# A new order of one attention turn on all five engines of a cross-attention and mixture-of-experts kernel

## The diff under test

All engines' turns are put in a new order. TensorE begins a turn with transposed scores, turns x2's norm after the query, and ends it with the last three mixes. VectorE does the second norm ahead of the maxima, spreads the routing's four small steps between the maxima, has the residual and its statistics apart from each other, and does its first weight split last. ScalarE, GpSimd and the DMA queue follow the new order. Some explicit waits of TensorE are dropped or moved into the mix, where another wait already holds or a later place serves. Helpers (`norm1`, `routed`, `output_normed`, `residual`, `negated`, `second_turned`) are cut into parts with the same instructions. The tail after the last turn calls the parts in the old order. No instruction that computes is added or taken out.

```diff
--- before.py
+++ after.py
@@ -471,10 +471,10 @@
                     read_q(i + 3)
                 if b2 is not None:
                     store(b2)
+                if i < NT - 1:
+                    read_m(i + 1)
                 if f2 is not None:
                     write_q(f2)
-                if i < NT - 1:
-                    read_m(i + 1)
                 for u in weight_units(i + 1):
                     load_w(u)
                 if i == 2:
@@ -564,10 +564,10 @@
 
             def chosen(t):
                 pool.wait_ge(s.oh_d, t + 1)
+                wait(pool, s.cum_d, t)
                 wait(pool, s.rk_ps, t)
                 pool.tensor_tensor(sel[:], oh[:, 0, :], oh[:, 1, :], ALU.add).then_inc(s.sel_d, 1)
                 pool.wait_ge(s.sel_d, t + 1)
-                wait(pool, s.cum_d, t)
                 pool.tensor_tensor(cum[:, (t + 1) % 2, :], cum[:, t % 2, :], sel[:], ALU.add).then_inc(s.cum_d, 1)
 
             def tail_of(t, q):
@@ -596,16 +596,16 @@
                 f1, f2, sc, mt, b1, b2 = stages(i)
                 if b2 is not None and b2 > 0:
                     dispatch(b2 - 1, (b2 - 1) % 2)
-                if b2 is not None:
-                    rows_lo(b2, b2 % 2)
-                    least(b2)
-                    chosen(b2)
                 if f1 is not None:
                     rstd1(f1)
                 if b2 is not None:
-                    tail_of(b2, b2 % 2)
+                    least(b2)
+                    chosen(b2)
+                    rows_lo(b2, b2 % 2)
                 if b1 is not None:
                     rstd2(b1)
+                if b2 is not None:
+                    tail_of(b2, b2 % 2)
                 if i == 1:
                     pad_ids()
 
@@ -676,30 +678,33 @@
                 units = weight_units(i)
                 if f2 is not None and f2 > 0:
                     turned(f2)
+                if mt is not None:
+                    exps(mt, 0)
                 if b1 is not None:
                     output_out(b1)
-                if f2 is not None and f2 > 0:
-                    query(f2)
                 if b2 is not None:
                     second_turned(b2)
                 if mt is not None:
-                    exps(mt, 0)
                     exps(mt, 1)
+                if b2 is not None:
+                    rows_hi(b2)
+                if f2 is not None and f2 > 0:
+                    query(f2)
+                if mt is not None:
+                    exps(mt, 2)
+                    exps(mt, 3)
                 if b1 is not None:
                     output_turned(b1)
-                if mt is not None:
-                    exps(mt, 2)
-                if b2 is not None:
-                    routing_exp(b2)
                 for u in units[0:1]:
                     split_w_hi(u)
                 if mt is not None:
-                    exps(mt, 3)
                     exps(mt, 4)
                 if f1 is not None:
                     normed1(f1)
                 for u in units[1:2]:
                     split_w_hi(u)
+                if b2 is not None:
+                    routing_exp(b2)
 
             def output_out(t):
                 act.wait_ge(s.pv_d, 4 * t + 4)
...
@@ -897,34 +912,51 @@
                 dve.tensor_reduce(mx[:, first:first + n], ps[:, (NG * t + g) % 3, 0:n * KW].rearrange("p (h k) -> p h k", h=n)[:, :, 0:NK],
                                   AX.X, ALU.max).then_inc(s.mx_d, 1)
 
+            ov = o_ps.rearrange("p (h d) -> p h d", h=H)
+
+            def shares(t):
+                dve.wait_ge(s.otr_ps, t + 1)
+                dve.reciprocal(rec[:], ov[:, :, DH]).then_inc(s.rec_d, 1)
+
             def output_normed(t):
-                dve.wait_ge(s.otr_ps, t + 1)
-                ov = o_ps.rearrange("p (h d) -> p h d", h=H)
-                dve.reciprocal(rec[:], ov[:, :, DH]).then_inc(s.rec_d, 1)
                 dve.wait_ge(s.rec_d, t + 1)
                 wait(dve, s.oT_ps, t)
                 dve.tensor_tensor(o32[:].rearrange("p (h d) -> p h d", h=H), ov[:, :, 0:DH],
...
@@ -1016,6 +1048,8 @@
                 dve.wait_ge(s.mx_d, NG * (t + 1))
                 dve.tensor_scalar(nb16[:, 0:H].rearrange("q (h n) -> q h n", h=2), mx[:].rearrange("q (n h) -> q h n", h=2), -1.0 / S_SCORE, None,
                                   ALU.mult).then_inc(s.nb_d, 1)
+
+            def bounds_turned(t):
                 dve.wait_ge(s.nb_d, t + 1)
                 wait(dve, S[f"md_w{t % 2}"], 16 * (t // 2))
                 dve.transpose(nbT[:, t % 2, :], nb16[:]).then_inc(s.nbT_d, 1)
@@ -1025,43 +1059,57 @@
                 units, earlier = weight_units(i), weight_units(i - 1)
                 if b2 is not None and b2 > 0:
                     positions(b2 - 1)
+                if b2 is not None:
+                    normed2(b2)
                 if sc is not None:
                     maxima(sc, 0)
                     maxima(sc, 1)
-                if b2 is not None:
-                    normed2(b2)
-                if sc is not None:
-                    maxima(sc, 2)
-                if f2 is not None and f2 > 0:
-                    query_lo(f2)
+                if f1 is not None:
+                    stats1(f1)
                 if i == NT - 1:
                     split_w_lo(earlier[1])
                 if i == NT - 2:
                     full_blocks()
                 if b1 is not None:
+                    shares(b1)
+                if f1 is not None:
+                    aggregated1(f1)
+                if b1 is not None:
                     output_normed(b1)
+                if sc is not None:
+                    maxima(sc, 2)
                 if b2 is not None:
-                    routed(b2)
+                    logits_out(b2)
+                if sc is not None:
+                    maxima(sc, 3)
+                if b2 is not None:
+                    largest(b2)
+                if f2 is not None and f2 > 0:
+                    query_lo(f2)
+                if b2 is not None:
+                    places(b2)
+                if sc is not None:
+                    maxima(sc, 4)
+                if b2 is not None:
+                    one_hot(b2)
                 if i == NT - 2:
                     first_schedule()
-                if sc is not None:
-                    maxima(sc, 3)
-                if f1 is not None:
-                    norm1(f1)
                 for u in earlier[1:2] if i < NT - 1 else []:
                     split_w_lo(u)
                 if sc is not None:
-                    maxima(sc, 4)
-                for u in units[0:1]:
-                    split_w_lo(u)
+                    maxima(sc, 5)
                 if b1 is not None:
                     residual(b1)
                 if sc is not None:
-                    maxima(sc, 5)
+                    negated(sc)
+                if b1 is not None:
+                    stats2(b1)
+                if sc is not None:
+                    bounds_turned(sc)
                 if b1 is not None:
                     aggregated(b1)
-                if sc is not None:
-                    negated(sc)
+                for u in units[0:1]:
+                    split_w_lo(u)
                 if i == 0:
                     bo_split()
 
...
@@ -1199,7 +1251,8 @@
 
             def turn_normed(t):
                 pe.wait_ge(s.xn_d, t + 1)
-                wait(pe, s.q_lo, t)
+                if t <= 4:
+                    wait(pe, s.q_lo, t)
                 for c in range(DC):
                     last = nc.tensor.transpose(q_ps[:, c * P:(c + 1) * P], xn[:, c * P:(c + 1) * P], ident)
@@ -1281,7 +1334,9 @@
                     pe.wait_ge(s.vt_d, 3 * B)
                 if k == 0:
                     pe.wait_ge(S[f"m_in{slot}"], 16 * (t // 4 + 1))
-                wait(pe, s.p_done, seq - 1)
+
+                if k >= 2:
+                    pe.wait_ge(s.p_done, seq - 1)
                 keys = None if kink is None else kinks[:, kink * N_KEYS:(kink + 1) * N_KEYS]
                 bank = ps[:, 3 + seq % 2, :]
@@ -1308,7 +1363,12 @@
                 if t == 0 and g == 0:
                     pe.wait_ge(s.v_done, 10)
                 for k2 in range(2):
+
+                    if g == 3 and k2 == 1 and t >= 2:
+                        pe.wait_ge(s.sel_d, t - 1)
                     for j in range(4):
+                        if g == 3 and k2 == 1 and j == 2:
+                            pe.wait_ge(s.q_lo, min(t + 5, NT))
                         p, hh = 2 * g + j // 2, j % 2
                         if hh and k2:
@@ -1320,7 +1380,6 @@
 
             def second_turned(t):
                 pe.wait_ge(s.xn2_d, t + 1)
-                wait(pe, s.ohr_d, t)
                 for c in range(DC):
                     last = nc.tensor.transpose(misc[:, c * P:(c + 1) * P], xn2[:, c * P:(c + 1) * P], ident)
                 last.then_inc(s.x2T_ps, 1)
@@ -1338,7 +1397,9 @@
                 last.then_inc(s.lg_ps, 1)
 
             def output_back(t):
```

(66 more changed lines are left out.)

## What the kernel has to compute

```python
x = x + xattn(layernorm(x), ctx)       # 2 x 1024 queries, 154 keys, 16 heads of 16, ALiBi bias, softmax
x = x + ffn(layernorm(x))              # 8 experts, top 2
def ffn(x):                            # D = 256, F = 1024
    gate = softmax(x @ Wg + bg); topk_scores, idx = top_k(gate, 2)
    w = topk_scores / (sum(topk_scores) + 1e-8)
    return sum_e w_e * (gelu(x @ W1[e] + b1[e]) @ W2[e] + b2[e])
```

## Baseline

| | before |
|---|---|
| time, median of 3 runs | 435.87 us |
| the profiled execution's own time | 434.47 us |
| its span in the trace | 432.7 us |
| TensorE matmul (PE) busy | 390.4 us, 90% |
| VectorE (DVE) busy | 326.3 us, 75% |
| ScalarE (ACT) busy | 221.6 us, 51% |
| GpSimd (POOL) busy | 182.3 us, 42% |
| chain that ended last | PE 64%, DVE 16%, DMA 7%, issue 5% |

### Its profile

One profiled execution on the slowest core, in us unless ns is written; L12 is line 12 of the kernel. 1 busy time (PEld: TensorE's weight loads), 2 busy tenths in 40 slices (PEclk: granted clock), 3 DMA queues, 4 the chain that ended last, 5 costly groups with the idle time before them and its releaser, 6 DMA issues.

```text
span 432.7 us, 15327 instructions
## 1 busy us (share of the span) xinstructions
PE 390.4 (90%) x4882; PEld 307.0 (71%) x4882; DVE 326.3 (75%) x989; ACT 221.6 (51%) x587; POOL 182.3 (42%) x273
## 2 busy tenths in 40 slices
PE   4669799999999999889999999999999999999960
PEld 3546576777768877777787777776777777777740
DVE  6577789999999977772779888876687777777760
ACT  2336577777777754663665444444444444444420
POOL 3301357777677644344155433332323333333341
PEclk9988989999999999999999999999999999999995
DMA  7548667787887753245335463343332333333210
GB/s 272 132 108 253 220 230 223 215 244 222 220 220 211 208 160 136 89 136 90 126 62 76 76 126 51 51 52 51 51 44 40 44 44 47 44 50 48 27 14 0
DMA packets 75218, 51.02 MB, mean 118 GB/s; under 512 B 50560, under 2 KB 69120, under 8 KB 75008
## 3 DMA queue, kind: packets, MB, share of 16 engines
q1 hardware_dynamic: 67944, 41.57, 36.4%
q0 software_dynamic: 7152, 8.47, 12.1%
q10 hardware_dynamic: 48, 0.01, 0.0%
HBM read 28.59 MB, written 17.50 MB: 107 GB/s over the span
## 4 chain that ended last, share of the span: by engine, by line
PE 64%; DVE 16%; DMA 7%; issue 5%; SPq 2%; POOL 2%; ACT 1%; DVEq 0%; ACTq 0%; POOLq 0%
PE ps L1196 61%; DVE mx L897 5%; DVE wts L882 4%; DMA area<-in_x 2%; DMA md<-nbT 2%; PE ps L1331 2%; PE ps L1325 1%; DMA out<-stage,row_id 1%; DVE xn L827 1%; DMA area<-qd 1%; DVE st L817 1%; DVE area L1115 1%; DVE area L927 1%; DMA kd<-area 0%; DVE area L1113 0%
## 5 line engine op out<-in xcount | busy, mean ns | idle before, releaser
L1196 PEld LDWEIGHTS ps<-stage,wts 128*128 x1872 | 131.3, 98 | 41.0 <-issue 1.8
L1196 PE MATMUL ps<-stage,wts 128*128 128x128 f16 x1872 | 156.1, 219 | 1.0 <-issue 1.0
L1196 PE MATMUL ps<-wts,area 128*128 x624 | 151.4, 327 | 0.0
L788 ACT ACTIVATE area<-ps,late 128x128 f32<-128x128 f32 x312 | 89.0, 370 | 113.9 <-PE ps L1196 113.9
L615 POOL DMA_INDIRECT out<-stage,row_id x39 | 70.5, 1807 | 128.3 <-DVE stage L1148 71.4
L1196 PE MATMUL ps<-area 128*128 128x128 f16 (+3 forms) x832 | 67.1, 235 | 5.8 <-DMA area<-qd 3.8
L1113 DVE TENSOR_SCALAR area<-area 128x512 f16<-128x512 f32 x78 | 33.8, 433 | 41.4 <-ACT area L788 40.8
L1196 PEld LDWEIGHTS ps<-area 128*128 128x128 f16 (+1 forms) x832 | 50.9, 103 | 15.4 <-issue 5.9
L656 ACT ACTIVATE area<-ps 128x512 f32<-128x512 f32 x80 | 47.4, 597 | 22.8 <-PE ps L1196 21.7
L897 DVE TENSOR_REDUCE mx<-ps 128x3 f32<-128x462 f32 (+1 forms) x96 | 53.1, 574 | 5.6 <-PE ps L1196 5.6
L1115 DVE SCALAR_TENSOR_TENSOR area<-area 128x512 f16<-128x512 f32 x78 | 54.9, 704 | 2.7
(11 more groups left out here) (131 smaller groups left out, 397.7 us busy)
## 6 DMA issues: line engine op xcount, KB each, us to landing
stage<-in_w SPq DMA_DIRECT2D x32, 512.0 KB, 4.5
area<-qd SPq DMA_DIRECT2D x16, 256.0 KB, 3.4
qd<-wts SPq DMA_DIRECT2D x48, 64.0 KB, 3.2
area<-in_x SPq DMA_DIRECT2D x16, 128.0 KB, 5.1
out<-area SPq DMA_DIRECT2D x16, 128.0 KB, 3.1
xlist<-pad_rows SPq DMA_DIRECT2D x15, 130.0 KB
area<-in_b SPq DMA_DIRECT2D x1, 1024.0 KB, 5.2
area<-in_kink SPq DMA_DIRECT2D x1, 944.0 KB, 5.6
```

Source lines behind the costliest of these rows:

```text
L788: last = nc.scalar.activation(h32[par][:, c * P:(c + 1) * P], h_ps[par][m][:, f * P:(f + 1) * P], ACT.Gelu_apprx_tanh, bias=b1T[:, ds(numb ...
L1196: return nc.tensor.matmul(out_, lhsT, rhs, start=start, stop=stop, skip_group_check=skip)
```

## Forecast, written ahead of the run

VectorE and TensorE were taken as near their limit, so only idle time could be won: 435.87 - 2.8 - 2.8 = 430.3 us, with about 0.5 us given back 430.8 us; range 425.5 to 437.0 us.

## On the chip

New time over old: 1.0115, so slower.

The changed kernel takes 440.37 us (median of 10 runs, 437.74 to 444.62), the kernel before beside it 435.61 us (10 runs). The ratio is 1.0115 with a 95% interval of 1.0084 to 1.0146: slower by 1.15%, where 430.8 us was forecast and 437.0 us was the upper end.

A forecast was written before the change was run, and what follows sets the result against it.

The forecast's parts named there:

- The early turns: First ten of the sixteen turns: norm and transposes spread among other work cut idle time by 0.25 to 0.3 us each.
- The late turns: Late turns: the norm's new place removes most of TensorE's 4.5 us wait over four turns; 2.8 us net gain.
- Half a microsecond lost at the hand-over to the experts: End of the last turn, which now ends in mixes: about 0.5 us given back at the hand-over to the experts.
- The strongest way to the other side: Each turn's end: VectorE waits for the later projection, 0.2 us in sixteen turns, 439 us; slower by over 0.2%: chance 0.21.

## Looking back

### Why the prediction was wrong

**The main cause.** The change made the kernel slower, 440.37 us against 435.61 us, because VectorE now asks for the x tile of the first norm earlier in a turn than the DMA queue can bring it. The statistics of the first norm moved from behind the fourth group of maxima to behind the second. The load of x did not move against the loads beside it in the queue: it stands behind the third write of the query, which now comes later as VectorE's step for it does (6.2 us of the queue's waiting between 50 and 150 us, none before), and behind two weight loads of 512 KB. In a turn from the middle of the early part the distance from issue to use fell from 7.7 us to 4.4 us, where x takes 4.6 us to land in the median, and the waits for x rose from 2.1 to 14.3 us between 40 and 200 us. With only the load of x put ahead of the weights, the changed kernel took 430.69 us, 9.7 us less (8.4 us by the ratios to the kernel before); the same edit took 1.9 us, by the ratio, off the kernel before. With every weight load cut from 512 to 64 KB, which leaves most weights unloaded and the engines' work as it was, the changed kernel took 424.31 us against 430.50 us of the old order with the same cut. On the issue order, the Trainium skill's page "DMA: Bandwidth & Descriptors", section "Queues, rings and completion order", says that each DMA engine takes a ring's descriptors in the order in which they were put there. The traces agree: in the median the 128 KB tile landed 4.6 us after its issue behind the weights and 2.9 us ahead of them, and in the kernel before 5.1 and 2.6 us.

**The early turns: a gain of 0.25 to 0.3 us in each of the first ten, 2.8 us in sum.** This is the step that failed. It counted idle time between compute engines and no transfer, and took for granted that what VectorE reads would be there. Measured, the part up to the tenth second norm became 6.6 us longer. Of these 3.7 us were lost ahead of the first one, in turns 0 and 1, which lie for the most part ahead of the 50 us from which the prediction counted: the waits for x there are 2.74 and 4.66 us, against one of 2.07 us before. The size was off in the other direction too: the three of its turns that do not wait for x are 9.00 to 9.14 us instead of 9.96 us or more, three times the forecast gain of a turn. Each of them follows a turn that a wait for x had made long. Small loads show what the order gives when transfers are in time: 6.2 us in all.

**The late turns: a gain of 2.8 us, from TensorE's wait for the norm.** This held, with 2.2 us in place of 2.8. From the tenth second norm to the last the kernel gained 2.2 us, and between 155 and 205 us TensorE's wait for the norm fell from 4.5 to 1.9 us, and VectorE's for the logits from 3.0 to 1.2 us. These turns load no x.

**Half a microsecond lost at the hand-over to the experts.** Nothing is lost there: 217.9 us before and 217.7 us after, from the last second norm to the end, and 14.4 us in both from the norm before it to the last.

**The strongest way to the other side: the residual waits for a projection that comes later, 439 us.** The time of 439 us is near the measured one, but the mechanism is not the cause. The wait is there, 10.0 us between 40 and 215 us in place of 3.5 us. With the projection put back ahead of the last scores it was 2.8 us, and the kernel took 441.16 us (438.46 to 443.26), no less; but TensorE then waited 21.1 us on weight loads for the output's norm, which stands behind the wait for x, so this run doesn't price the longer loop by itself. What rules it out as the main cause is the run with x ahead of the weights: its projection stayed behind the last scores, and it took 430.69 us.

**What stays open.** Moving the statistics back late took 5.2 us off and made a new wait of TensorE for GpSimd (11.3 us on weight loads), so it does not size the effect by itself. No run separates the later write of the query from the earlier use of x, or puts the read of the scores' bounds back behind the query's writes: ahead of them it kept the queue waiting for 25.1 us between 50 and 150 us, against 0.2 us before. After x was put ahead, one execution, the longest of ten, showed 9.3 us of TensorE waiting for the bounds' trip through DRAM, needed now at the head of the turn, and 34.6 us of the queue waiting for their write. With small loads the queue's wait was 5.1 us. This trip is the next candidate for what still separates 430.69 us from 424.31 us; no run tells how large it is in a typical execution.

### What to carry to other kernels

When an order is changed so that an instruction runs earlier, list the transfers that it reads as well as the engines that it waits for, and compare the distance from issue to use with the time to landing in the trace; an input without any wait in the old trace may have had only a little to spare (here 7.7 us of distance at 4 to 6 us of latency). A small load on the critical path goes ahead of large ones in the same queue, and the queue's own waits belong to the order: a late step of VectorE held the query's third write in nine of ten turns, and behind it everything else. And a turn's shortest instances tell what the engines can do; if turns of the same work differ by whole microseconds, look at what the long ones wait for before judging the order.

### What the runs showed of the hardware

A short wait was followed by a lower TensorE clock and cost more than its own length. In the 12.39 us turn of the changed kernel, where x was 1.85 us late, TensorE was busy for 1.19 us of three, and then its clock fell (time, PE, PEld, DVE, ACT, POOL, granted clock, DMA share, GB/s):
```profile
108.00:111.00 3.00, 2.81 (x30) 2.50 (x28) 2.47 (x6) 1.77 (x5) 2.13 (x6) 1.00 0.83 266
111.00:114.00 3.00, 1.19 (x15) 0.89 (x12) 0.94 (x4) 1.81 (x5) 2.11 (x4) 1.00 0.60 216
114.00:117.00 3.00, 2.73 (x35) 2.04 (x39) 3.00 (x11) 0.81 (x2) 1.51 (x4) 0.50 0.33 72
117.00:120.00 3.00, 3.00 (x52) 1.91 (x44) 1.93 (x8) 2.72 (x6) 1.31 (x3) 0.93 0.91 269
```
From 114 to 117 us the granted clock is 0.50, which is the 1.2 GHz level, and TensorE's timeline shows the first mix of that turn beside that of the turn before it in the same kernel:
```profile
102.91 0.65 PE L1248 MATMUL ps<-area,wts 128*32 128x128 f32 x16 [1.12 <-DVE o L924]
```
```profile
114.27 1.08 PE L1248 MATMUL ps<-area,wts 128*32 128x128 f32 x16 [2.09 <-DVE o L924]
```
The same 16 matmuls took 1.08 us instead of 0.65 us. The idle time of 1.12 us left the clock at 1.00, that of 2.09 us was followed by the fall. Later in this turn VectorE waited 1.07 us for the projection, which it did not in the turn before. The turn was 3.4 us longer than an undisturbed one with 1.85 us of waiting for x; the turn with the 3.11 us wait was 4.5 us longer, with 0.69 of the clock from 74 to 78 us. The turns with waits of 0.97 to 1.33 us were 1.2 to 1.6 us longer.
